# Out projection in fp32r parts, low parts of the up stack and of the down weights made elsewhere

## What was changed

The out projection takes its weights and its input in fp32r high and low parts, 48 matmuls in place of 16. ScalarE makes the weights' high part in rounds 9 to 12, GpSimd the low part, VectorE the low part of the attention output; the weights are loaded earlier. The low part of the LoRA and bias stack is worked out once on a copy folded to 68 rows of 512 columns and put into the stack's rows by eight DMAs. The low part of a down weight is made by ScalarE writing the negated rounded weight into a tile of its own, onto which a DMA issued by GpSimd adds the full weight; VectorE no longer does this. Tiles are laid out anew for it.

```diff
-UP_B = 4
+UP_B, FOLDS = 1, 4
+FOLDED = LR + 1
...
-FULL_ROUNDS, HIGH_ROUNDS, LOW_ROUNDS = [9, 11, 13, 15, 18, 20, 21], [16, 16, 17, 18, 20, 21], [19, 20]
+FULL_ROUNDS, HIGH_ROUNDS = [9, 11, 13, 15, 18, 19], [16, 16, 17, 18, 20, 21]
+TURNED_ROUNDS, OUT_ROUNDS = [10, 14, 18, 20], [9, 10, 11, 12]
+DN_EARLY, DN_LATE = 3, 8
...
+        def dn_slot(j):
+            return j if j < DN_EARLY else DN_EARLY + (j - DN_EARLY) % DN_LATE
...
+            sp.dma_start(folded[0][0:FOLDS * FOLDED, :], up_fold).then_inc(lora_in, 16)
...
             sp.dma_start(s_dn[:], s_dn_in).then_inc(scales_in, 16)
             for j in range(EARLY):
                 load_step(j)
-            sp.dma_start(xo[:], x_own.rearrange("(t p) d -> p t d", p=P)).then_inc(xo_in, 16)
+            sp.wait_ge(q_ready, TT)
+            sp.wait_ge(new_idx, 2)
+            sp.dma_start(wo_raw[:], wo).then_inc(wo_in, 16)
             sp.wait_ge(kn_ready, KT)
             sp.wait_ge(values_ready, TT)
             sp.wait_ge(qT_ready, TT)
             sp.wait_ge(q_rstd, TT)
-            sp.dma_start(wo_raw[:], wo).then_inc(wo_in, 16)
             for j in range(EARLY, SLOTS):
                 load_step(j)
+            sp.dma_start(xo[:], x_own.rearrange("(t p) d -> p t d", p=P)).then_inc(xo_in, 16)
+            sp.wait_ge(upB_high, 16)
+            sp.wait_ge(lora_l, UP_B)
+            for c in range(FOLDS):
+                cols, first = slice(c * (F // FOLDS), (c + 1) * (F // FOLDS)), c * FOLDED
+                for row, n in ((low_rows.start, LR), (low_rows.start + LR, FOLDED)):
+                    sp.dma_start(upB[row:row + n, cols].bitcast(F32), folded[2][first:first + n, :].bitcast(F32)).then_inc(upB_low, 16)
...
-            for dst, src, done in ((upB, up_b, upB_high), (upA, up_a, upA_high), (dnA, dn_a, dnA_high), (dnB, dn_b, dnB_high)):
-                nc.gpsimd.dma_start(dst[:], src).then_inc(done, 16)
+            for dst, src, done in ((folded[1][folds, :], up_fold, fold_high), (upB[:], up_b, upB_high), (upA[:], up_a, upA_high), (dnA[:], dn_a, dnA_high), (dnB[:], dn_b, dnB_high)):
+                nc.gpsimd.dma_start(dst, src).then_inc(done, 16)
             query_factor(1, 6)
-            for i in range(UP_B):
-                at = slice(i * (F // UP_B), (i + 1) * (F // UP_B))
-                if i == 0:
-                    pool.wait_ge(lora_in, 16 * 2)
-                    pool.wait_ge(upB_high, 16)
-                    pool.wait_ge(q_rstd, TT)
-                else:
-                    pool.wait_ge(lora_l, i)
-                nc.gpsimd.tensor_tensor(upB[low_and_bias, at], upB_raw[low_and_bias, at], upB[low_and_bias, at].bitcast(F32),
-                                        ALU.subtract).then_inc(lora_l, 1)
-            for i, (w, col, n) in enumerate(((upA, C_UPA, KD), (dnA, C_DNA, HT))):
-                if i == 0:
-                    pool.wait_ge(ffn_dma, 16)
-                    pool.wait_ge(upA_high, 16)
-                    pool.wait_ge(lora_l, UP_B)
-                else:
-                    pool.wait_ge(dnA_high, 16)
+            pool.wait_ge(lora_in, 16 * 2)
+            pool.wait_ge(fold_high, 16)
+            pool.wait_ge(q_rstd, TT)
+            nc.gpsimd.tensor_tensor(folded[2][folds, :], folded[0][folds, :], folded[1][folds, :].bitcast(F32), ALU.subtract).then_inc(lora_l, 1)
+            pool.wait_ge(lora_l, UP_B)
+            for c in range(KD):
+                pool.wait_ge(wo_high_ready, c + 1)
+                nc.gpsimd.tensor_tensor(wo_low[:, c, :], wo_raw[:, c, :], wo_high[:, c, :].bitcast(F32), ALU.subtract).then_inc(wo_low_ready, 1)
...
+            def down_low(j):
+                pool.wait_ge(turned_high, j + 1)
+                nc.gpsimd.dma_start(dn_low[dn_slot(j)][:].bitcast(F32), half_of(slots[j % SLOTS][FULL], 1), accum_op=ALU.add).then_inc(low_dn[dn_slot(j)], 16)
             for j in range(PREP - 2):
                 weight_low(j)
+                down_low(j)
...
+                nc.scalar.activation(wo_high[:, c, :], wo_raw[:, c, :], ACT.Copy).then_inc(wo_high_ready, 1)
...
                 nc.scalar.activation(half_of(slots[j % SLOTS][HIGH], half), half_of(slots[j % SLOTS][FULL], half), ACT.Copy).then_inc(high, 1)
+                if half == 1:
+                    nc.scalar.activation(dn_low[dn_slot(j)][:], half_of(slots[j % SLOTS][FULL], half), ACT.Copy, scale=-1.0).then_inc(turned_high, 1)
...
+                if i in OUT_ROUNDS:
+                    out_weights_high(OUT_ROUNDS.index(i))
...
+            def turned_low(i):
+                t, half = i // 2, i % 2
+                at = slice(t * P, t * P + P)
+                dve.wait_ge(o_out, i + 1)
+                nc.vector.tensor_tensor(oS[1][:, 2 * half:2 * half + 2, at], turned_out(i).rearrange("p (c q) -> p c q", c=2),
+                                        oS[0][:, 2 * half:2 * half + 2, at].bitcast(F32), ALU.subtract).then_inc(o_low, 1)
...
-            def weight_low(j):
-                full_w, high_w, low_w = [half_of(slots[j % SLOTS][w], 1) for w in (FULL, HIGH, LOW)]
-                dve.wait_ge(high, 2 * j + 2)
-                nc.vector.tensor_tensor(low_w, full_w, high_w.bitcast(F32), ALU.subtract).then_inc(low_dn, 1)
...
+                if i in TURNED_ROUNDS[:-1]:
+                    turned_low(TURNED_ROUNDS.index(i))
                 if i in FULL_ROUNDS:
                     if i == FULL_ROUNDS[0]:
                         dve.wait_ge(scales_in, 16 * 2)
                     k = FULL_ROUNDS.index(i)
                     dequantise(k // 2, k % 2)
-                if i in LOW_ROUNDS:
-                    weight_low(LOW_ROUNDS.index(i))
+                if i == TURNED_ROUNDS[-1]:
+                    turned_low(HALVES - 1)
...
-            dequantise(PREP - 2, 1)
-            dequantise(PREP - 1, 0)
+            for half in range(2):
+                dequantise(PREP - 2, half)
             dve.wait_ge(uh, 2)
             nc.vector.tensor_tensor(uS[last_rows, :], u_bank[last_rows, 0:T], uS[last_rows, :].bitcast(F32), ALU.subtract).then_inc(ul, 1)
+            dequantise(PREP - 1, 0)
...
-                if 1 <= j and j + PREP - 4 < HT:
-                    weight_low(j + PREP - 4)
...
-                    pe.wait_ge(o_out, i - 1)
+                    pe.wait_ge(o_low, i - 1)
...
             def project_out(half, i):
-                pairs = [(wo_raw[:, c, i * P:i * P + P], oS[:, c, :]) for c in (2 * half, 2 * half + 1)]
-                mm = products(op_bank[i][:, 0:T], pairs, half == 0, half == 1)
+                chunks = (2 * half, 2 * half + 1)
+                if half == 1 and i == 0:
+                    pe.wait_ge(wo_low_ready, KD)
+                w_high, w_low = [[w[:, c, i * P:i * P + P] for c in chunks] for w in (wo_high, wo_low)]
+                o_high, o_rest = [[o[:, c, :] for c in chunks] for o in oS]
+                products(op_bank[i][:, 0:T], zip(w_high, o_high), half == 0, False)
+                if half == 0 and i == 0:
+                    pe.wait_ge(wo_low_ready, 2)
+                products(op_bank[i][:, 0:T], zip(w_low, o_high), False, False)
+                if i == 0:
+                    pe.wait_ge(o_low, HALVES - 1 + half)
+                mm = products(op_bank[i][:, 0:T], list(zip(w_high, o_rest)), False, half == 1)
...
-            pe.wait_ge(wo_in, 16)
             pe.wait_ge(o_out, HALVES - 1)
+            pe.wait_ge(wo_high_ready, 2)
...
+                    pe.wait_ge(upB_low, 16 * 2 * FOLDS)
...
-                pe.wait_ge(low_dn, j + 1)
+                pe.wait_ge(low_dn[dn_slot(j)], 16 if j < DN_EARLY + DN_LATE else 32)
                 for t in tiles:
                     at = slice(t * P, t * P + P)
-                    pairs = hi_lo([x[:, at] for x in xs], [slots[j % SLOTS][w][:, D:] for w in (HIGH, LOW)])
+                    pairs = hi_lo([x[:, at] for x in xs], [slots[j % SLOTS][HIGH][:, D:], dn_low[dn_slot(j)][:]])
...
+        "up_fold": np.concatenate([up_b, b_up], 0).reshape(FOLDED, FOLDS, F // FOLDS).transpose(1, 0, 2).reshape(FOLDS * FOLDED, -1),
```

More of the change, by code:

```diff
@@ L88, in two_pi_parts, with build @@
     return parts + [float(np.float32(rest))]
-def build(nc, ints, own_pages, csts, masks_in, xT, x_rows, x_own, wq, wkv, wo, kv_rows, w_steps, s_up_in, s_dn_in, ffn_in, up_a, dn_a, up_b, dn_b, out):
+def build(nc, ints, own_pages, csts, masks_in, xT, x_rows, x_own, wq, wkv, wo, kv_rows, w_steps, s_up_in, s_dn_in, ffn_in, up_a, dn_a, up_b, up_fold, dn_b, out):
     keep = ExitStack()
@@ L109, in build @@
         e = ExitStack()
-        upB_raw = sb("upB_raw", [P, F], F32, e)
+        folded = [sb(f"folded{n}", [P, F // FOLDS], dt, e) for n, dt in (("raw", F32), ("high", F32R), ("low", F32R))]
         e.close()
@@ L138, in build @@
         x1 = [sb(f"x1{p}", [P, KD, T], F32R, e) for p in "HL"]
+        dn_late = [sb(f"dn_late{j}", [P, D], F32R, e) for j in range(DN_LATE)]
         e.close()
@@ L156, in build @@
         xT_raw, wq_raw = sp_("xT_raw", [P, KD, T]), sp_("wq_raw", [P, KD, D])
```

(70 more changed lines are left out.)

## What the kernel has to compute

```python
q, k, v = x @ Wq.T, x @ Wk.T, x @ Wv.T           # rms norm and rope on q and k
k_blocks, v_blocks = scatter of k, v into the paged cache; k_all, v_all gathered by the table
p = softmax(q @ k_all.T * SCALE within a window of 256 keys)
o = p @ v_all
x1 = o @ Wo.T                                    # the out projection: 256 x 512 per core
w_up, w_down = (q4 - 7.5) * scale                # 4 bit codes held as int32, blocks of 64
y1 = x1 @ w_up + b_up + x1 @ up_lora_a @ up_lora_b
x2 = relu(y1)                                    # 256 x 2048 per core
out = x + x2 @ w_down + b_down + x2 @ down_lora_a @ down_lora_b
```

## The kernel as it stood

| what | us |
|---|---|
| time, median of 3 runs (125.38 to 126.54) | 125.95 |
| time of the profiled execution | 125.43 |
| its span in the profile, slowest core (all cores 121.9 to 123.6) | 123.6 |
| PE busy in the span | 116.8 (95%) |
| DVE busy | 103.5 (84%) |
| ACT busy | 64.9 (52%) |
| POOL busy | 65.3 (53%) |
| DVE low parts of the down weights, 16 operations | 23.9, mean 1.494 each |
| chain of waits: PE's share | 73% of the span |
| TensorE's granted clock, all 40 slices | 9 of 9 (full) |

### Profiler output for the unedited kernel

One profiled execution on the slowest core, in us unless ns is written; L12 is line 12 of the kernel. 1 busy time (PEld: TensorE's weight loads), 2 busy tenths in 40 slices (PEclk: granted clock), 3 DMA queues, 4 the chain that ended last, 5 costly groups with the idle time before them and its releaser, 6 DMA issues.

```text
span 123.6 us, 2236 instructions; the slowest of 8 cores (121.9 to 123.6 us)
## 1 busy us (share of the span) xinstructions
PE 116.8 (95%) x752; PEld 99.7 (81%) x752; DVE 103.5 (84%) x237; ACT 64.9 (52%) x192; POOL 65.3 (53%) x71
## 2 busy tenths in 40 slices
PE   6899959997999999999999999999999999999990
PEld 6884428885688888889988999999999999988860
DVE  1799559899989676999898879999999999999032
ACT  4010359998587696878833547444444144451000
POOL 3304672888999926996791443333333846531000
PEclk9999999999999999999999999999999999999999
DMA  4899778459999299999960000455455400000004
GB/s 87 190 292 315 221 158 211 152 114 216 337 298 324 74 286 234 347 311 318 323 266 3 0 0 5 162 176 163 142 172 180 174 27 0 0 0 5 0 0 170
DMA packets 6295, 19.94 MB, mean 161 GB/s; under 512 B 747, under 2 KB 1515, under 8 KB 5867
## 3 DMA queue, kind: packets, MB, share of 16 engines
q1 hardware_dynamic: 4972, 15.79, 41.2%
q0 software_dynamic: 1024, 3.80, 11.5%
q10 hardware_dynamic: 288, 0.22, 0.6%
HBM read 19.28 MB, written 0.52 MB: 160 GB/s over the span
## 4 chain that ended last, share of the span: by engine, by line
PE 73%; DMA 10%; POOL 5%; DVE 3%; SPq 2%; ACT 2%; issue 1%; DVEq 0%; POOLq 0%
PE bank L994 48%; DMA wkv_raw<-wkv 10%; PE bank L1139 8%; PE bank L1121 5%; PE bank L1109 5%; PE bank L1011 3%; POOL rstd L367 2%; PE bank L1205 2%; POOL km L374 1%; SPq L293 1%; POOL rope_S L401 1%; DVE xgTL L738 1%; PE bank L1062 1%; ACT xgTH L505 1%; ACT sq L498 1%
## 5 line engine op out<-in xcount | busy, mean ns | idle before, releaser
L452 POOL TENSOR_TENSOR low<-full,high 128x512 fp32r<-128x512 f32 x16 | 21.3, 1335 | 27.6 <-ACT high L583 27.6
L583 ACT ACTIVATE high<-full 128x512 fp32r<-128x512 f32 x32 | 19.5, 631 | 22.4 <-DVE full L927 22.4
L932 DVE TENSOR_TENSOR low<-full,high 128x512 fp32r<-128x512 f32 x16 | 23.9, 1494 | 0.0
L994 PE MATMUL bank<-x1H,high 128*128 128x256 f32 x64 | 18.4, 287 | 0.0
L994 PE MATMUL bank<-x1H,low 128*128 128x256 f32 x64 | 18.0, 281 | 0.0
L994 PE MATMUL bank<-x1L,high 128*128 128x256 f32 x64 | 17.9, 280 | 0.0
L927 DVE SCALAR_TENSOR_TENSOR full<-int,s_up 128x512 f32<-128x512 int32 x16 | 15.8, 986 | 0.0
L994 PEld LDWEIGHTS bank<-x1H,high 128*128 128x128 f32 x64 | 12.1, 189 | 1.0 <-POOL low L452 0.5
L994 PE MATMUL bank<-high,x2H 128*128 128x512 f32 x32 | 12.6, 395 | 0.0
L994 PE MATMUL bank<-high,x2L 128*128 128x512 f32 x32 | 12.6, 394 | 0.0
L994 PE MATMUL bank<-low,x2H 128*128 128x512 f32 x32 | 12.6, 393 | 0.0
(11 more groups left out here) (175 smaller groups left out, 278.5 us busy)
## 6 DMA issues: line engine op xcount, KB each, us to landing
int<-w_steps SPq DMA_DIRECT2D x16, 512.0 KB, 10.6
wkv_raw<-wkv SPq DMA_DIRECT2D x2, 512.0 KB, 11.4
s_up<-s_up_in SPq DMA_DIRECT2D x1, 1024.0 KB, 9.6
upB<-up_b POOLq DMA_DIRECT2D x1, 1024.0 KB, 7.8
wo_raw<-wo SPq DMA_DIRECT2D x1, 1024.0 KB, 8.4
dnA<-dn_a POOLq DMA_DIRECT2D x1, 768.0 KB, 10.3
xT_raw<-xT SPq DMA_DIRECT2D x2, 256.0 KB, 5.1
wq_raw<-wq SPq DMA_DIRECT2D x2, 256.0 KB, 7.1
```

The lines of the kernel that those rows point to most:

```text
L452: nc.gpsimd.tensor_tensor(low_w, full_w, high_w.bitcast(F32), ALU.subtract).then_inc(low_up, 1)
L583: nc.scalar.activation(half_of(slots[j % SLOTS][HIGH], half), half_of(slots[j % SLOTS][FULL], half), ACT.Copy).then_inc(high, 1)
L932: nc.vector.tensor_tensor(low_w, full_w, high_w.bitcast(F32), ALU.subtract).then_inc(low_dn, 1)
L994: mm = nc.tensor.matmul(dst, w, m, start=(first and i == 0), stop=(last and i == len(pairs) - 1))
```

## A guess before measuring

The prediction took TensorE to bound the kernel wherever the change acts. From 125.95 us it took 1.2 for the out projection and added 0.5 for waiting in the attention, giving 125.25 us; it predicted 125.2 us, range 124.0 to 126.7.

## On the chip

The kernel now needs 3.7% more time.

The changed kernel takes 130.4 us where the kernel before takes 125.7 us: the ratio is 1.037, with a 95% interval of 1.022 to 1.053. It is slower, outside the range given. Two of its four timed executions had two cores at a granted clock of 0.83 and are in no comparison here, which leaves 131.22 and 129.61 us. The cores are far apart now, from 123.1 to 129.4 us of span in the profiled execution (the one of 131.22 us), and the time is that of the slowest, core 3. In the one of 129.61 us, whose trace was not kept, they go from 125.1 to 127.8 us, and core 4 is the slowest.

A forecast was written before the change was run, and what follows sets the result against it.

The forecast's parts named there:

- the folded copy: GpSimd: one folded and four weight subtractions replace four of the stack, about 1 us more, ahead of an existing wait.
- The out projection's term: Out projection on TensorE: 48 fp32r matmuls at 0.12 us replace 16 float32 ones, 7.0 to 5.8 us, 1.2 us off.
- The attention's term: Attention, rounds 9 to 12: four ScalarE roundings and VectorE's low parts add 0.5 us of new waiting of TensorE.
- The low parts of the down weights: Feed-forward part: made about seven steps ahead, so even a slow adding DMA should land in time; no time counted.
- VectorE's freed time: Feed-forward part: VectorE loses 16 low parts of 1.5 us, but TensorE waits for VectorE nowhere there; nothing counted.
- The way to a slower kernel: Attention: fuller ScalarE and VectorE, late negated copies; 2.5 us lost against 1.2 gained, 127.3 us; slower given 0.17.

## Afterwards

### Why the prediction was wrong

**The main cause was in no term.** The forecast, 125.2 us, took 1.2 us off for the out projection, put 0.5 us on for the attention, and counted the folded copy only as GpSimd's work. It never asked when the eight copies that bring the folded low part into the stack's rows land. Four of the eight have 17 rows, and these rows, 2 KB each, go one after another as if on one DMA engine, in turn with the packets of the DMAs that add the down weights; the copies also stand in the queue behind the weight loads. The last row came at up to 74.9 us. TensorE stood up to 3.6 us for them on the cores where that was too late, and on one its clock was at half for 6.8 us. With each 17-row copy cut in 16 rows and one row, and nothing else changed, the time went from 130.4 to 126.9 us: about 3.5 of the 4.7 us that the change cost. Issued ahead of the weight loads with their 17 rows kept, the copies cost nothing either, 126.9 us.

**The out projection's term had the right mechanism and not the result.** It was to fall from 7.0 to 5.8 us, as 48 products of 0.12 us. From its first matmul to the first product with x1, the output of the out projection, it measured 6.06 us where nothing interrupts it, so 0.94 us of the 1.2 us are there; the transpose between the products, 0.2 us, had been left out. In the changed kernel it took 7.7 us, for TensorE waits 1.4 us in its second half for the low part of the last attention output. VectorE makes that part after a dequantisation of 3.92 us, an operation that takes 0.68 us when GpSimd is quiet. This turned a gain of 0.94 us into a loss of 0.7 us. With the copies cut and the adding DMAs taken out again, the operation took 1.24 us, the wait was gone, and the time was 125.9 us, level with before and not faster: the feed-forward part took 0.8 us longer than before, 0.6 us of it a wait of TensorE for a low part of GpSimd's.

**The rest of the gap.** With the copies cut, the median core span of the compared executions is 123.7 us against 122.65 us before. 0.7 us of that are the out projection, and from the first to the last product with x1 it takes 45.7 us in place of 45.2 us. These two make 1.2 us, near the 1.05 us of the spans and the measured 1.0% of the time. The 0.5 us arise in the first steps of the feed-forward part, 0.16 us of them in a wait for a low part that VectorE makes of the hidden values; the rest has no cause shown.

**The attention's term was too high.** 0.5 us of new waiting was counted for four more roundings on ScalarE and the low parts on VectorE. The out projection starts at 60.1 us, against 60.0 us before (means of the eight cores), so the term was 0.1 us at most.

**What held.** The low parts of the down weights, made by DMA, were in time: TensorE never waits for them. VectorE's freed time brought nothing, as forecast; of the 23.9 us, 12.1 us went back into longer down dequantisations.

**The way to a slower kernel was named wrongly.** Attention heads held up by fuller engines, and late negated copies of ScalarE, were to give 127.3 us. The heads were on time. Most of the loss came from a DMA, and the rest from VectorE's work around the last attention output.

### What to carry to other kernels

When a change moves a small result by DMA, ask for its landing time and not only for its bytes: count the rows of each copy, since the copies of 17 rows trailed here and those of 16 did not, and look at what stands before it in the queue. Cutting off the odd row, or issuing it earlier, was worth 3.5 us here. When work is taken off VectorE by giving GpSimd DMAs to issue between its own operations, look at what VectorE still does beside it. Putting the short result that TensorE waits for ahead of the long operation took away the 1.4 us wait, but 0.7 us of it came back one step later. And judge by the slowest core: in the profiled execution six of the eight waited 1.3 us or less for the copies, and the time was set by the one that waited 3.6 us and lost its clock.

### What the runs showed of the hardware

- The last 38 to 61 row packets behind the copies of 17 rows of 2 KB ran without overlap, 0.08 us apart, or 0.25 us apart in turn with a packet of an adding DMA (0.18 us). With the odd row cut off, the last row came at 62.9 to 65.6 us in place of 69.1 to 74.9 us. The single row that was cut off went as 16 packets of 128 bytes.
- With the copies cut, each of the 120 dequantisations on VectorE (two SBUF inputs) that took over 0.75 us ended 0.55 or 0.56 us behind the end of an arithmetic operation of GpSimd; beside a DMA issue alone they took 0.69 us at most. The Trainium skill, in "SBUF — State Buffer", section "SBUF: two separate sides", says that VectorE with two SBUF inputs and GpSimd share a pair of ports as an exclusive lock, held for a whole instruction. The trace agrees, in that every stretched operation ended at the same distance behind one of GpSimd's.
- 19 of these 120 lasted across two arithmetic operations of GpSimd, up to 3.92 us in place of 0.68 us. Without the adding DMAs none did, of 70 stretched ones before the change and of 56 with VectorE making the low parts again. Why the turn doesn't pass to VectorE between the two is not shown.
- TensorE of core 3 waited 3.6 us, to 75.5 us, and its granted clock was half from 74.0 to 80.8 us. That of core 5 waited 3.2 us, to 75.4 us, with a granted clock of 1.00 all through.
